# A layer of attention, scan and experts: the last values product in the next batch, and earlier loads

### Which function is being tuned?

```python
x = x + cross_attention(layernorm(x), ctx, Wq, bq, Wk, bk, Wv, bv, Wo, bo)   # x: 16 x 64 x 512, ctx: 16 x 512 x 512, 16 heads of 32
x = x + mamba(layernorm(x), ...)                                            # 1024 channels, 16 states
h = layernorm(x)                                                            # 1024 tokens
top_vals, top_ids = top_k(h @ router_w.T + router_b, 2)                     # 8 experts, 2 for each token
p = softmax(top_vals)
for e in range(8):                                                          # W[e], V[e]: 512 x 1024, W_out[e]: 1024 x 512
    b = h[tokens of e] @ V[e]
    x[tokens of e] += p * ((h[tokens of e] @ W[e]) * (b * sigmoid(b))) @ W_out[e]
```

### Which lines change?

The values product of a batch's last pair of heads moves behind the first projection of the next batch, and the normalising of the batch's context with it. VectorE's order in a step becomes row maximum, copy of the probabilities, low half of K. Wo and the contexts of batches 2 and 3 are loaded in the first block, and the zeroing is cut into 16 pieces between the loads of the contexts. Experts 0 and 1 are loaded in norm 3's block; routing and experts become one block; a new table, filled by VectorE, names the next expert that has rows, and its weights are fetched when the first tile of the expert before it is worked on. If the first two experts with rows are others than 0 and 1, they are loaded after the routing.

```diff
@@ first block, SP
+                        sp.dma_start(Wo[:, :, :], a["L0_xattn_Wo"].rearrange("(k p) n -> p k n", p=P)).then_inc(o_in, 16)
+                        for b in range(2):
+                            sp.wait_ge(t_mm, KD * (b + 1))
+                            sp.dma_start(ctxs[:, b, :, :], ctx_d[b + 2].rearrange(
+                                "(k p) d -> p k d", p=P)).then_inc(ctx_in[b], 16)
@@ attention, SP
-                    sp.dma_start(Wo[:, :, :], a["L0_xattn_Wo"].rearrange("(k p) n -> p k n", p=P)).then_inc(o_in, 16)
+                    def zero_rows(i):
+                        sp.dma_start(xs_d[ds(i * ZR, ZR), :].rearrange("(s p) d -> p s d", s=2),
+                                     zeros[0:ZR // 2, :].unsqueeze(1).to_broadcast([ZR // 2, 2, D])
+                                     ).then_inc(xs_zero, 16)
                     sp.wait_ge(z_ok, 1)
-                    sp.dma_start(xs_d.rearrange("(s p) d -> p s d", p=P),
-                                 zeros[:, :].unsqueeze(1).to_broadcast([P, NS, D])).then_inc(xs_zero, 16)
-                    with sp.Fori(0, NT - 1) as t:
+                    with sp.Fori(0, NT - 2) as t:
                         for b in range(2):
-                            sp.wait_ge(t_mm, KD * (2 * t + b + 1))
-                            sp.dma_start(ctxs[:, b, :, :], ctx_d[ds(2 * t + b + 2, 1)].rearrange(
+                            sp.wait_ge(t_mm, KD * (2 * t + b + 3))
+                            sp.dma_start(ctxs[:, b, :, :], ctx_d[ds(2 * t + b + 4, 1)].rearrange(
                                 "g (k p) d -> p (g k) d", p=P)).then_inc(ctx_in[b], 16)
+                            zero_rows(2 * t + b)
...
@@ attention, PE
-                    def batch(g, b, nxt, nxt2, fin=None):
+                    def batch(g, b, nxt, nxt2, fin=None, first=False):
                         scores(g, b, 0)
                         for u in range(NP):
                             if nxt:
                                 project(pe, g + 1, 1 - b, u)
+                            if u == 0 and not first:
+                                values(g - 1, 1 - b, NP - 1)
...
-                        values(g, b, NP - 1)
...
+                    values(B - 1, 1, NP - 1)
@@ attention, DVE
                             if u == 0 and not first:
                                 q_low(g, 1)
+                            if u + 1 < NP:
+                                row_max(g, b, u + 1)
+                            copy_probs(g, u)
+                            if u == 0 and not first:
+                                context(g - 1, 1 - b)
                             if nxt and u >= KD:
                                 k_low(dve, g + 1, u)
-                            if u + 1 < NP:
-                                row_max(g, b, u + 1)
                             if nxt2 and u % 2 == 0:
                                 ctx_low(dve, g + 2, b, u // 2)
-                            copy_probs(g, u)
...
+                    def context(g, b):
                         dve.wait_ge(s_exp, 2 + NP * (g + 1))
...
@@ norm 3, SP
+                for e in range(2):
+                    for m in (V_, W_, O_):
+                        load_expert(sp, m, e, e).then_inc(in_[m][e], 16)
@@ routing, DVE (and the block of its own taken away)
+                    c.link(dve.tensor_scalar(have[:, :], ntile[:, :], 0.0, None, ALU.is_gt))
+                    c.link(dve.tensor_scalar(past_e[:, :], pastn[:, :], float(E), None, ALU.subtract))
...
+                    dve.tensor_copy(fetch[:, :], some[:, :]).then_inc(tab_ok, 1)
+                    dve.tensor_copy(nxt_e[:, :], nexts[:, :]).then_inc(tab_ok, 1)
@@ experts, SP
+                    def step(s, b, rows_of_next=True):
+                        e = sp.value_load(nxt_e[0:1, ds(s, 1)], min_val=0, max_val=E - 1)
+                        want = sp.value_load(fetch[0:1, ds(s, 1)], min_val=0, max_val=1)
+                        buf = buffer_of(sp, s - 1)
+                        rows(s + 1, 1 - b)
+                        first = isinstance(s, int) and s == 1
+                        for m in (V_, W_, O_):
+                            done = (PCS, 2 * PCS, HEAD - PCS)[m] if first else PER * (s - 1) + (0, PCS, HEAD - PCS)[m]
+                            sp.wait_ge(lo, HEAD + done)
                             plain(sp)
-                            sp.dma_start(w_all[m][:, ds(buf, 1), :, :].rearrange("p b c n -> p (b c n)").rearrange(
-                                "p (k f) -> p k f", f=(FH, FH, D)[m]), a["L0_ffn_" + name][ds(e, 1)].rearrange(
-                                "e (k p) f -> p (e k) f", p=P), cond=new).then_inc(in_[m][b], 16)
+                            load_expert(sp, m, buf, e, cond=want != 0).then_inc(in_[m][1 - b], 16)
...
+                    for i, table in enumerate((eid, nxt_e)):
+                        e = sp.value_load(table[0:1, 0:1], min_val=0, max_val=E - 1)
+                        for m in (V_, W_, O_):
+                            sp.wait_ge(in_[m][i], 16)
                             plain(sp)
+                            load_expert(sp, m, i, e, cond=e != i).then_inc(in_[m][i], 16)
+                    sp.wait_ge(sc_done, 16 * 2 * NT)
+                    rows(0, 0)
+                    rows(1, 1)
+                    step(1, 1)
...
```

More of the change, by code:

```diff
@@ L109, in plain, with norm_phase @@
             eng.sem_inc(carried, 1)
-        def norm_phase(tag, xnT, keep=None, load=None, use=None):
+        def norm_phase(tag, xnT, keep=None, load=None, use=None, bank=None):
             with ExitStack() as st:
@@ L120, in norm_phase @@
                 xn = keep if keep is not None else sb(tag + "xn", [P, 2, D])
-                bank = [ps(tag + f"bank{i}", [P, KD, P]) for i in range(2)]
+                bank = bank or [ps(tag + f"bank{i}", [P, KD, P]) for i in range(2)]
                 chain = sem(tag + "dve_chain")
@@ L196, in build @@
             QD = sb("Q_doubled", [P, NP, TOK])
+            Wo = sb("Wo", [P, KD, D])
             head_of = sb("head_parity", [P, 2])
@@ L436, in _ @@
                             ctx_low(dve, 1, 1, j)
-            Wo = sb("Wo", [P, KD, D])
             qs = sb("q_blocks_HL", [P, NP, 2, P], F32R)
@@ L456, in build @@
             xbo = sem("bo_added")
+            ZR = NS * P // B
             def q_part(g, h):
@@ L467, in _ @@
                 def _(sp):
-                    sp.dma_start(Wo[:, :, :], a["L0_xattn_Wo"].rearrange("(k p) n -> p k n", p=P)).then_inc(o_in, 16)
+                    def zero_rows(i):
+                        sp.dma_start(xs_d[ds(i * ZR, ZR), :].rearrange("(s p) d -> p s d", s=2),
+                                     zeros[0:ZR // 2, :].unsqueeze(1).to_broadcast([ZR // 2, 2, D])
+                                     ).then_inc(xs_zero, 16)
                     sp.wait_ge(z_ok, 1)
-                    sp.dma_start(xs_d.rearrange("(s p) d -> p s d", p=P),
-                                 zeros[:, :].unsqueeze(1).to_broadcast([P, NS, D])).then_inc(xs_zero, 16)
-                    with sp.Fori(0, NT - 1) as t:
+                    with sp.Fori(0, NT - 2) as t:
                         for b in range(2):
-                            sp.wait_ge(t_mm, KD * (2 * t + b + 1))
-                            sp.dma_start(ctxs[:, b, :, :], ctx_d[ds(2 * t + b + 2, 1)].rearrange(
+                            sp.wait_ge(t_mm, KD * (2 * t + b + 3))
+                            sp.dma_start(ctxs[:, b, :, :], ctx_d[ds(2 * t + b + 4, 1)].rearrange(
                                 "g (k p) d -> p (g k) d", p=P)).then_inc(ctx_in[b], 16)
-                    sp.wait_ge(xs_zero, 16)
+                            zero_rows(2 * t + b)
+                    for i in range(2 * (NT - 2), B):
+                        zero_rows(i)
+                    sp.wait_ge(xs_zero, 16 * B)
                 @block.gpsimd
@@ L551, in _ @@
                     pe.wait_ge(o_in, 16)
-                    batch(0, 0, True, True)
+                    batch(0, 0, True, True, first=True)
                     batch(1, 1, True, True)
@@ L681, in _ @@
                     batch(B - 1, 1, False, False)
+                    context(B - 1, 1)
                     finish(NT - 1)
@@ L1156, in build @@
         wbuf = sb0("weight_buffer_of_slot_tile", [P, NS], I32)
+        nxt_e = sb0("next_expert", [P, NS], I32)
+        fetch = sb0("next_expert_wanted", [P, NS], I32)
         with ExitStack() as st:
@@ L1159, in build, with load_expert @@
             xrow = sb("xn_rows", [P, NT, D])
-            xnT = sb("xnT3", [P, KD, TOK])
             rw = sb("router_wT", [P, KD, E])
             rb = sb("router_b", [P, E])
-            bankL = ps("bankL", [P, 512])
+            V_, W_, O_ = range(3)
+            PCS = 4
+            PER = 3 * PCS
+            COLS = KD * FH // PCS
+            w_all = [sb(n, [P, 2, PCS, COLS]) for n in ("Ve", "We", "Woe")]
+            in_ = [[sem(f"{n}_in{i}") for i in range(2)] for n in ("ve", "we", "woe")]
```

(92 more changed lines are left out.)

### What does the profiler show before the change?

The page is one execution under the profiler, slowest core; times in us unless marked ns, Lnnn a source line. Parts: engine busy times, 40 slices in busy tenths (PEclk is TensorE's granted clock), DMA queues, the critical chain, the costliest instruction groups (busy, mean ns, idle before and its releaser), DMA issues. The chain is left out here.

```text
span 2016.2 us, 26953 instructions
## 1 busy us (share of the span) xinstructions
PE 1722.8 (85%) x7634; PEld 1299.8 (64%) x7634; DVE 1393.2 (69%) x2420; ACT 1078.5 (53%) x1945; POOL 523.3 (26%) x696
## 2 busy tenths in 40 slices
PE   6689999999999998669889889888870999999992
PEld 5378787787778776446447547534350788888881
DVE  5144444455545445249999999999952899999993
ACT  3534343444334333456656656655520788888881
POOL 0200000000000000328768768767723000000003
PEclk9889999999999998779969969969965999999996
DMA  4320000001000000432202202200004355363104
GB/s 151 126 78 22 22 21 21 21 21 42 21 21 21 0 0 1 120 126 63 98 8 63 101 5 63 85 1 1 1 1 183 136 198 206 127 240 134 63 27 136
DMA packets 83984, 139.72 MB, mean 69 GB/s; under 512 B 8064, under 2 KB 40976, under 8 KB 83904
## 3 DMA queue, kind: packets, MB, share of 16 engines
q1 hardware_dynamic: 78448, 121.27, 17.5%
q0 software_dynamic: 5456, 17.54, 2.7%
HBM read 214.69 MB, written 18.48 MB: 116 GB/s over the span
## 5 line engine op out<-in xcount | busy, mean ns | idle before, releaser
L940 PE MATMUL bankY<-state_C,ident 128*128 128x256 f32 x1024 | 364.7, 457 | 81.6 <-POOL state_C L859 79.3
L859 POOL TENSOR_TENSOR state_C<-state,BC_rows 128x256 f32<-128x256 f32 x512 | 390.0, 762 | 168.9 <-DVE state L1141 159.2
L1141 DVE TENSOR_TENSOR_SCAN state<-dA,bank_dx 128x256 f32<-128x256 f32 x512 | 346.2, 676 | 13.1 <-DVE bank_dx L1099 8.1
L940 PEld LDWEIGHTS bankY<-state_C,ident 128*128 128x128 f32 x1024 | 188.3, 211 | 236.7 <-POOL state_C L859 193.8
L1027 ACT ACTIVATE dA<-delta,channel_params 128x252 f32<-128x252 f32 x512 | 248.2, 502 | 130.6 <-DVE state L1141 128.5
L245 PE MATMUL bankJ<-Wv_HL,ctxT_HL 128*128 128x512 f32 x768 | 213.7, 433 | 1.5 <-DVE ctxT_HL L258 1.5
L1099 DVE TENSOR_TENSOR bank_dx<-bank_dx,BC_rows 128x256 f32<-128x256 f32 x512 | 211.6, 413 | 1.1
L629 DVE TENSOR_REDUCE neg_max<-bankS 128x1 f32<-128x512 f32 x128 | 88.5, 692 | 173.7 <-PE bankS L496 167.0
L578 ACT ACTIVATE prob<-bankS,neg_max 128x512 f32<-128x512 f32 x128 | 88.1, 688 | 216.1 <-DVE neg_max L629 216.1
L245 PE MATMUL bankJ<-ctxT_HL,Wk_HL 128*128 128x512 f32 x768 | 192.1, 399 | 0.0
L832 POOL DMA_DIRECT2D channel_params<-in_L_attn_A_log x1 | 0.9, 908 | 730.8 <-POOLq L126 730.8
(11 more groups left out here) (195 smaller groups left out, 2828.0 us busy)
## 6 DMA issues: line engine op xcount, KB each, us to landing
Ve<-in_L_ffn_V SPq DMA_DIRECT2D x23, 2048.0 KB
We<-in_L_ffn_W SPq DMA_DIRECT2D x23, 2048.0 KB
Woe<-in_L_ffn_W_out SPq DMA_DIRECT2D x23, 2048.0 KB
ctx_rows<-in_ctx SPq DMA_DIRECT2D x16, 1024.0 KB, 5.1
Win<-in_L_attn_W_in SPq DMA_DIRECT2D x64, 256.0 KB, 3.0
BC_rows<-bc_scratch SPq DMA_DIRECT2D x16, 1024.0 KB, 10.7
slot_rows_scratch<-zeros SPq DMA_DIRECT2D x1, 5888.0 KB, 21.9
slot_rows<-slot_rows_scratch SPq DMA_DIRECT2D x23, 256.0 KB, 2.7
```

The lines of the kernel that those rows point to most:

```text
L859: pl.tensor_tensor(hc[:, n % 4, :], hs[:, n % 4, :], BC[:, q % 2, 1, n, :], ALU.mult).then_inc(hc_ok, 1)
L940: pe.matmul(bankY[j % 2][:, 0:QT], ident[:, :], hc[:, n % 4, :], start=(n == 0), stop=(n == N - 1)).then_inc(y_mm, 1)
L1141: dve.tensor_tensor_scan(hs[:, n % 4, :], dA[:, i % NA, :], bx[i % NX], 0.0, ALU.mult, ALU.add).then_inc(sc, 1)
```

### What were the times without the change?

| what | value |
|---|---|
| median of three runs | 2017.73 us |
| profiled execution: its own time, its span | 2017.81 us, 2016.2 us |
| PE busy | 1722.8 us (85%) |
| DVE busy | 1393.2 us (69%) |
| ACT busy | 1078.5 us (53%) |
| POOL busy | 523.3 us (26%) |
| granted clock, 140 to 200 us | 0.91 |
| granted clock, each 100 us from 200 to 700 us | 0.93, 0.95, 0.97, 0.94, 0.94 |
| granted clock, 700 to 760 us | 0.97 |
| granted clock, each 100 us from 1600 to 1900 us | 1.00, 1.00, 1.00 |
| PE and DVE busy in 200 to 300 us | 95.43 us, 47.82 us |

### Did it help?

New time over old: 0.9532, so faster.

The changed kernel takes 1923.57 us (median of four runs, 1922.51 to 1925.69) against 2018.39 us of the kernel before in the same session: a ratio of 0.9532, 95% interval 0.9515 to 0.9548, or 95 us less. The profiled execution took 1925.69 us (span 1923.8 us), the slowest of the four; so the traces of the two kernels are 92.4 us apart and not 95.

A forecast was written before the change was run, and what follows sets the result against it. TensorE was taken to set the attention's pace; savings of 29 (waits) + 30 (clock) + 2 (last boundary) + 13 (attention's start) + 7 (before the experts) = 81 us gave 1937 us, range 1922 to 1962.

The forecast's parts named there:

- The idle vanishes and the clock stays up: At every attention batch boundary TensorE's idle was expected to vanish and its granted clock to stay at the upper level.
- 30 us of clock: In the attention, between 140 and 760 us, about 30 us lost to TensorE's lowered clock were to be regained.
- 29 us of waits: At 14 attention batch boundaries, TensorE's waits for the copy of the last turned probabilities, 2.1 us each, were to go.
- How the idle goes: At batch boundaries: next scores and 3 us of projection precede the values product; VectorE does row maximum and copy before K's low halves.
- 2 us at the last boundary: At the boundary of the attention's last batch, 2 us were to be saved.
- 13 us at the attention's start: Of TensorE's waits for Wo (11.1 us) and the third context (12.5 us), only the second was to be saved, about 13 us.
- 7 us in front of the experts: Loading experts 0 and 1 in norm 3 removes ScalarE's 5.5 us wait for the first V and one block boundary: about 7 us.
- the added table work: In the routing, VectorE's extra work on the table was expected to lie under the scatter.
- The fetch one expert ahead gives nothing in the steady tiles: In the experts' steady tiles no engine waits for weights, so fetching ahead was expected to give nothing.
- The way to a slower kernel: K's low halves come late for projections two steps on; TensorE waits 1.5 us in four steps of 15 batches: 90 us.

### Why was the prediction right, and which of its terms was mis-sized?

The prediction was 1937 us, 81 us less than before; measured are 1923.57 us, 95 us less. The main cause of the outcome is the boundary between two batches of the attention. TensorE waited there 2.1 us for VectorE's copy of the last turned probabilities, and ran the work behind it at a lower clock. With the attention's two halves (the values product moved into the next batch, VectorE's copy ahead of the low half of K) undone together and all else as changed, the kernel took 1992.39 us and not 1923.57 us, and all these waits were back, 15 times about 2.1 us. So some 70 of the 95 us are the boundaries'. The traces of the kernel before and the changed one put it at 72 us: 69.1 us at 14 boundaries and 3.1 us at the last. In the trace with both halves undone the 14 boundaries cost 4.4 us less than in the kernel before, as the clock fell for the longer time at 3 of them and not at 6; why it does so is open.

**The idle vanishes and the clock stays up: right.** In the 592 us from the first transposes of probabilities to the last steps of the fifteenth batch TensorE of the changed kernel has no idle and a granted clock of 1.00; before, it was busy 631.7 of 663.9 us at 0.94.

**30 us of clock: right.** The shares of the clock that were read off the kernel before add up to 34 us between 140 and 760 us; the prediction took 30. With eight useless matmuls put into each wait of the kernel before, and the wait as long as ever, the clock stayed at 1.00 and the 14 boundaries, each from the start of a batch's last projection to that of the next batch's second, took 170.5 us and not 202.1 us: 31.6 us, for which TensorE's idle is the cause. In the trace, ten us around a boundary have a mean clock of 0.83 at eight boundaries and 0.66 at six. In TensorE: Matmul & The Clock Gate, section Terms, the Trainium skill has the penalty as the time at the reduced clock multiplied by the share of the clock that is missing; by that rule these clocks give 34.0 us, near the 31.6 us measured. That is a little too much here, as at some of the six the clock is low already in the idle, where it costs nothing (a mean of 0.67 in the idle from 187.70 to 188.66 us). Perfetto Trace Analysis, section Matmul Optimizations, of the Trainium skill, has it that matmuls should run back to back because the engine scales its power with its use; the kernel with the useless matmuls, 29 us faster than the one without, bears this out.

**29 us of waits: the mis-sized term.** They were 37.5 us: from the 170.5 us of the 14 boundaries with the waits filled to their 133.0 us in the changed kernel, at the same clock. The prediction took the total that the list of waits gives, 2.1 us for a boundary. A wait in that list runs from the end of a group of matmuls to the start of the next; but groups that follow at once overlap, a values product of 1.00 us being followed by the next group 0.81 us behind its own start. What a boundary costs is read from start to start. With the clock up, it was 4.01 us from the product of pair 6 to the next batch's first scores; the two products take 2 x 0.81 us of it, so 2.4 us are lost. In front of the last transposes another 0.4 us were lost (3.24 us from the start of the last projection where 2.82 us are enough), a second stop that the prediction left out. Over the 14 boundaries the two come to 2.7 us each.

**How the idle goes: right, and done twice.** The prediction named the moved product and VectorE's new order together. With the product put back at the end of its batch alone, the kernel took 1925.16 us, with VectorE's old order alone 1928.91 us: either half by itself removes the long waits at the 14 boundaries, which take 2.1 us and 5.2 us more than with both. In the new order the copy starts 0.5 us behind the start of the transposes and ends while the product of pair 6 runs; with the product moved, 3 us of projection cover even a late copy.

**2 us at the last boundary: a little low.** 3.1 us between the end of the fifteenth batch's projections and the end of the attention.

**13 us at the attention's start: right, a little low.** The first transposes of probabilities start 12.2 us earlier, and the projection behind them gains 2.2 us more, as it no longer runs at the lower clock behind a wait of 12.5 us; the prediction had no clock there. With Wo, the contexts and the zeroing loaded as before, the kernel took 1938.45 us, 15 us more, and norm 2 began 13.5 us later. As the prediction said, only one of the two waits counts: in the changed kernel the first probabilities still wait for GpSimd's addition of the bias, and TensorE for them 2.8 us. The first block became 1.3 us longer.

**7 us in front of the experts: right.** 7.3 us: with the first experts' weights loaded after the scatter the kernel took 1929.63 us, ScalarE's wait of 5.4 us for V was back, and 4.3 us of the 7.3 us were gone; the other 3.0 us stayed, with routing and experts still one block, which was not tried by itself. VectorE had done the added table work by 1439.3 us, 15 us ahead of the last scatter's issue, so that it lies under the scatter holds too.

**The fetch one expert ahead gives nothing in the steady tiles: borne out by the trace, not tried by itself.** From the second slot tile to the last copy of an expert's rows the changed kernel is 0.5 us slower, and the gather behind it took 1.9 us longer in the profiled execution, the slowest of four.

**The way to a slower kernel** (K's low halves late for later projections, 90 us) did not come: TensorE of the changed kernel has no wait for K in the stretch.

### What carries over to other kernels?

A short wait of a pacing engine, repeated at every turn of a loop, costs more than the list of waits shows: measure it from start to start against a turn without it, and add what the clock loses behind it, here 32 us on top of 38 us. Before moving work across a loop's turn, look at the order of the engine that it waits for: here taking VectorE's copy ahead of its low half of K removes the wait without the move, and the two together take only 2 to 5 us less than either alone. And where two waits stand in a row in front of a batch, taking both away saves only as much as the next thing in line allows: here 12 us of 23.6 us, as the first probabilities still waited for GpSimd.

### What did the runs show of the hardware?

An idle of about 2.1 us of TensorE was enough to bring its clock to the lower level behind it, at every one of the 14 boundaries, though the engine had been busy through the 40 us before, but for one stop of 0.2 us; waits of 0.2 us, 14 of them in the kernel with VectorE's old order, left it at 1.00. What one such idle costs in clock differs from boundary to boundary in one kernel: ten us around it have a mean clock of 0.83 or 0.66, and against the boundary with its wait filled 1.6 us or about 3.1 us are lost. Two kernels with the same waits (the kernel before, and the changed one with both halves back) had these in different numbers, 6 and 3 of the dearer kind among 14, which made 4.4 us between them.
